# Attention scores of four heads at a time: one burst of twelve 32-row matmuls in place of four stacked 96-row ones

## The chip, the cores and the metric

The kernel runs on one core of one Trainium2 chip. The metric is the device time of one execution in microseconds (us), median of several runs. TensorE (PE in the rows) has two clock levels here, 1.2 and 2.4 GHz; the profile gives the granted clock of a stretch as a share of the full one, so 0.5 is 1.2 GHz and 1.0 is 2.4 GHz.

## The reference, cut to what matters

Four sequences of 512 tokens, 512 channels, 16 heads of 32 channels. Self-attention with projections, then causal attention on the result with a given context as keys and values, then a layer of 64 experts (each token to 8 of them), a layernorm behind each:

```
Q, K, V = split_heads(Xn @ Wq + bq), split_heads(Xn @ Wk + bk), split_heads(Xn @ Wv + bv)
scores  = einsum('bhqd,bhkd->bhqk', Q, K) / sqrt(32)      # causal: keys up to the query only
A       = softmax(scores);  AV = einsum('bhqk,bhkd->bhqd', A, V);  out = AV @ Wo + bo
x = layernorm(x + self_attention(x))
x = layernorm(x + cross_attention(x, ctx, ctx))
x = layernorm(x + experts(x))
```

Only the computation of `scores` is touched by the change, and what prepares its operands.

## The kernel before, in words

Three phases follow each other: attention (to about 1030 us of the profile), experts (to about 1640 us), final layernorm. The attention phase goes over four sequences `b`, each with a self-attention (`a` = 0) and a cross-attention (`a` = 1). An attention is 64 heads' pieces: four groups `g` of four heads `j`, and in each group four query tiles `qi` of 128 queries. I call the four heads of one query tile a **unit**; its scores have 128, 256, 384 or 512 columns (`cols = P * (qi + 1)`), so a group has units of four sizes, and there are 4 x 2 x 16 = 128 units, 32 groups and 512 head pieces.

The work of one head piece `n` passes through three engines:

- PE: a scores matmul into PSUM bank `s_bank[n % 4]` (L691);
- DVE (VectorE): adds the mask, finds the row's extreme, in place in that bank (L932, a custom reduce, then a read of the accumulator);
- ACT (ScalarE): exponential out of that bank into `probs` (L823);
- PE: transposes of `probs` into one of three ring banks (L640);
- DVE for even `n` (L939), ACT for odd `n` (L831): copies the ring bank to `probsT`;
- PE, once in a unit: the `values` matmuls of four heads in four column tiles of 32 (L710).

The order is written out: `attention_steps` yields ("scores", i), then ("probsT", i-2), and `values` of a unit behind it. Each engine runs its part of this one list in order. PE and DVE take it as it is; ACT takes it through `copies_first`, which puts ("scores", n) behind ("probsT", n-2). A scores matmul `n` waits on `exped` until the exponential of head piece n-4 is done, since that is when its bank comes free (L689: `n - 3`).

Queries and keys are kept as a high part (fp32r) and the low rest, and a product takes three terms: high x high, high x low, low x high. A head has only 32 channels, so before, the three terms of one head are stacked to 96 rows: `stack_q` holds hi, hi, lo and `stack_k` holds hi, lo, hi, and one matmul with 96 rows gives the sum. A group's q and k parts lie in `part_q_hi`, `part_q_lo`, `part_k_hi`, `part_k_lo` with the four heads at partitions 0, 32, 64, 96; DMAs copy each 32-row strip to its place in the stacks. SyncE's queue issues most (L444, `stack_group`), GpSimd's the rest (L525, `stack_share`), 24 for a group. PE's first scores of a group wait for them. Each group's k and q are made in the group before it: in the self-attention by 12 projection matmuls each (L628), in the cross-attention by four transposes each (L640), then a high part on ACT (L809, L811) and a low part on DVE (L917, L920).

## Time and profile before

| | |
|---|---|
| time, median of 3 runs | 1686.02 us (1675.59 to 1687.46) |
| time of the profiled execution | 1686.17 us |
| its span, first to last instruction | 1684.6 us |
| mean granted clock | 0.873 |
| PE busy | 1280.7 us, 76% |
| PE weight loads (PEld) busy | 1035.1 us, 61% |
| DVE busy | 1009.1 us, 60% |
| ACT busy | 900.6 us, 53% |
| GpSimd (POOL) busy | 702.0 us, 42% |
| scores matmuls, L691 | 512, 227.9 us busy, mean 463 ns |
| waits of L691 ended by DMAs of stack_q | 23.8 us (high parts) and 11.3 us (low parts) |
| ACT waiting for DVE's reduce (L823 for L932) | 166.7 us in 137 waits |
| DVE waiting for PE's scores (L932 for L691) | 126.4 us in 182 waits |
| PE waiting for ACT's exponential (L640 for L823) | 112.0 us in 116 waits |

Busy time says how long an engine had an instruction in flight; matmuls overlap, so a busy PE is not a full PE. The last three rows are waits of one engine for another in the attention phase; they name who was late. The first kind of view to read is the one by stretches of time, since the three phases have different limits.

### The profile page before, as it was taken

How to read it: one execution, taken by the hardware profiler on the slowest of the kernel's cores; microseconds unless marked ns; L12 is line 12 of the kernel's file. 1: busy time of each engine (PE TensorE's matmuls, PEld its weight loads, DVE VectorE, ACT ScalarE, POOL GpSimd, SP SyncE). 2: the span in 40 equal slices, each digit the busy share in tenths (PEclk: the TensorE clock that was granted, in tenths of full speed). 3: DMA queues.
4: the chain of work that ended last, by engine and by line, in shares of the span. 5: the costliest groups of instructions: out<-in, count | busy, mean ns of one | idle time of the engine just before them, and what ended most of it. 6: DMA issues, size and time to landing. Idle time of an engine off the chain costs nothing. (4 is left out here: it accounts for less than half of the span.)

```text
span 1684.6 us, 30684 instructions
## 1 busy us (share of the span) xinstructions
PE 1280.7 (76%) x9288; PEld 1035.1 (61%) x9288; DVE 1009.1 (60%) x2404; ACT 900.6 (53%) x2070; POOL 702.0 (42%) x698
## 2 busy tenths in 40 slices
PE   5777787778777787777777761099999999999960
PEld 4565556555456565456665541098888888888850
DVE  4364576364676364675564762077777777777746
ACT  3363563463563463563562650077777777777740
POOL 2010321720321720321721323656767767777644
PEclk9799779798879788899899875599999999999985
DMA  7230413230413230413331211379999999999968
GB/s 228 64 96 16 120 39 103 67 98 11 117 42 106 63 94 16 116 42 109 82 85 32 74 28 53 102 215 273 275 280 281 281 278 277 274 274 284 278 129 299
DMA packets 117306, 240.07 MB, mean 143 GB/s; under 512 B 27152, under 2 KB 33040, under 8 KB 117136
## 3 DMA queue, kind: packets, MB, share of 16 engines
q1 hardware_dynamic: 79568, 156.63, 30.6%
q0 software_dynamic: 37568, 81.36, 20.4%
q8 instruction: 84, 1.38, 0.3%
q14 instruction: 86, 0.70, 0.1%
HBM read 134.95 MB, written 52.63 MB: 111 GB/s over the span
## 5 line engine op out<-in xcount | busy, mean ns | idle before, releaser
L823 ACT ACTIVATE probs<-s_bank,neg_max 128x384 f32<-128x384 f32 (+3 forms) x512 | 268.0, 526 | 173.5 <-DVE neg_max L932 166.7
L640 PE MATMUL ring<-ident,probs 128*128 128x128 f32 x1280 | 272.1, 322 | 113.9 <-ACT probs L823 112.0
L1141 POOL DMA_INDIRECT residual_sum<-y,slots x128 | 240.4, 1878 | 126.6 <-ACT y L1254 107.1
L640 PEld LDWEIGHTS ring<-ident,probs 128*128 128x128 f32 x1280 | 171.4, 159 | 175.3 <-issue 85.2
L691 PE MATMUL s_bank<-stack_k,stack_q 96*128 96x384 f32 (+3 forms) x512 | 227.9, 463 | 27.5 <-DMA stack_q<-part_q_lo 11.3
L1168 PE MATMUL ps_gu<-exT_hi,gu_hi 128*128 128x256 f32 x768 | 223.5, 291 | 0.0
L1168 PE MATMUL ps_gu<-exT_hi,gu_lo 128*128 128x256 f32 x768 | 218.2, 284 | 0.0
L1168 PE MATMUL ps_gu<-exT_lo,gu_hi 128*128 128x256 f32 x768 | 218.1, 284 | 0.0
L1282 DVE TENSOR_TENSOR gu_lo<-gu,gu_hi 128x1536 fp32r<-128x1536 f32 x64 | 112.5, 1758 | 173.8 <-ACT gu_hi L1217 173.8
L932 DVE CUSTOM_DVE_ANT_0 s_bank<-s_bank,mask,least 128x128 f32<-128x128 f32 (+3 forms) x256 | 137.6, 555 | 75.3 <-PE s_bank L691 73.0
L932 DVE CUSTOM_DVE_ANT_0 s_bank<-s_bank,mask 128x128 f32<-128x128 f32 (+3 forms) x256 | 123.8, 503 | 65.4 <-PE s_bank L691 53.4
L1133 POOL DMA_INDIRECT xe<-x_and_gates,slots x128 | 141.5, 1106 | 42.5 <-issue 28.0
L691 PEld LDWEIGHTS s_bank<-stack_k,stack_q 96*128 96x128 f32 x512 | 117.0, 229 | 63.9 <-issue 31.8
L831 ACT ACTIVATE probsT<-ring 128x128 f32<-128x128 f32 (+3 forms) x256 | 111.2, 434 | 81.6 <-PE ring L640 79.7
L1162 PE MATMUL ps_x<-eident,xe 128*128 128x128 f32 x512 | 78.0, 297 | 98.4 <-DMA xe<-x_and_gates,slots 67.9
L1168 PEld LDWEIGHTS ps_gu<-exT_hi,gu_hi 128*128 128x128 f32 x768 | 149.0, 194 | 0.1
L1217 ACT ACTIVATE gu_hi<-gu 128x1536 fp32r<-128x1536 f32 x64 | 95.0, 1485 | 100.4 <-DMA gu<-in_gate_up 100.3
L1168 PEld LDWEIGHTS ps_gu<-exT_lo,gu_hi 128*128 128x128 f32 x768 | 148.3, 193 | 0.0
L1168 PEld LDWEIGHTS ps_gu<-exT_hi,gu_lo 128*128 128x128 f32 x768 | 148.0, 193 | 0.0
L587 POOL DMA_INDIRECT slot_token<-ids,slot x128 | 125.8, 983 | 41.5 <-issue 37.8
L1162 PEld LDWEIGHTS ps_x<-eident,xe 128*128 128x128 f32 x512 | 68.7, 211 | 118.4 <-issue 99.5
L939 DVE COPY probsT<-ring 128x128 f32<-128x128 f32 (+3 forms) x256 | 124.7, 487 | 13.8 <-PE ring L640 12.7
(176 smaller groups left out, 2657.3 us busy)
## 6 DMA issues: line engine op xcount, KB each, us to landing
gu<-in_gate_up SPq DMA_DIRECT2D x64, 768.0 KB, 8.3
stack_q<-part_q_hi SPq DMA_DIRECT2D x256, 64.0 KB, 2.4
dn<-in_down SPq DMA_DIRECT2D x64, 256.0 KB, 4.1
stack_k<-part_k_hi SPq DMA_DIRECT2D x192, 64.0 KB
stack_k<-part_k_lo SPq DMA_DIRECT2D x128, 64.0 KB
dn<-in_down SPq DMA_DIRECT2D x64, 128.0 KB, 5.5
stack_q<-part_q_lo POOLq DMA_DIRECT2D x80, 64.0 KB, 2.3
xin<-in_x SPq DMA_DIRECT2D x4, 1024.0 KB, 5.6
```

Source lines behind the costliest of these rows:

```text
L587: pool.indirect_dma_start(table, bass.IndirectOffsetOnAxis(ap=slot8[:, t, j:j + 1], axis=0), ids[:, t:t + 1], None, bounds_check=SLOTS - 1 ...
L640: last = nc.tensor.transpose(bank[:, P * i:P * (i + 1)], src, ident[:, :])
L691: nc.tensor.matmul(s_bank[n % 4][:, 0:cols], stack["q", buf][:, j, qi * P:(qi + 1) * P], stack["k", buf][:, j, 0:cols], start=True, stop=T ...
L823: act.activation(probs[n % PROBS][:, 0:cols], s_bank[n % 4][:, 0:cols], ACT.Exp, bias=neg_max[g % 2][:, qi, j:j + 1], scale=-1.0, accum_ou ...
L831: act.activation(probsT[n % TURNED][:, 0:cols], bank[:, 0:cols], ACT.Copy).then_inc(free, 1)
L932: dve.tensor_tensor_reduce(s, s, mask[:, S - cols:S], -SCALE, first, ALU.add, ALU.min, neg_max[g % 2][:, qi, j:j + 1]).then_inc(maxed, 1)
L939: dve.tensor_copy(probsT[n % TURNED][:, 0:cols], bank[:, 0:cols]).then_inc(free, 1)
L1133: pool.indirect_dma_start(xe[i][:, t, :], None, xg, bass.IndirectOffsetOnAxis(ap=slots[:, e, t:t + 1], axis=0)).then_inc(gathered[i], 16)
L1141: pool.indirect_dma_start(acc[e % 2], bass.IndirectOffsetOnAxis(ap=slots[:, e, t:t + 1], axis=0), y[e % 2][:, t, :], None, compute_op=ALU. ...
L1162: last = nc.tensor.transpose(ps_x[:, c, t * P:(t + 1) * P], xe[e % 4][:, t, c:D:NC_], ident[:, :])
L1168: last = nc.tensor.matmul(dst, s, m, start=(n == 0), stop=(n == len(ops) - 1))
L1282: dve.tensor_tensor(gu_lo[i][:, :, :], gu[i][:, :, :], gu_hi[i][:, :, :], ALU.subtract).then_inc(gu_lo_done, 1)
```

## The change

The stacks, their DMAs, their semaphores and SyncE's and GpSimd's part in them go. The four part buffers are doubled (`i` = unit of group parity). PE computes the scores of all four heads of a unit when it comes to the first of them: twelve matmuls with 32 rows each, head `j` at the row tile that starts at partition 32 j, straight from the parts, one term for all four heads, then the next term, each head into its own bank. The wait on `exped` is now for all head pieces before this unit (`n` instead of `n - 3`), one increment of `scored` by 4 comes on the last of the twelve, and PE, too, takes the list through `copies_first`. DVE and ACT keep their order and their work.

```diff
-        part = {(w, p): sb(f"part_{w}_{p}", [P, S], F32R) for w in "qk" for p in ("hi", "lo")}
-        stack = {(w, i): sb(f"stack_{w}{i}", [3 * DH, HG, S], F32R) for w in "qk" for i in range(2)}
+        part = {(w, p, i): sb(f"part_{w}_{p}{i}", [P, S], F32R) for w in "qk" for p in ("hi", "lo") for i in range(2)}
...
-        def wait_stacked(eng, b, w, u):
-
-            if (w, u) == LATE:
-                return
-            eng.wait_ge(stacked[w, u % 2], b * stack_count(w, 2 * NC_ - 2 + u % 2) + (stack_count(w, u) + PRIME))
-            if u in SHARED[w]:
-                eng.wait_ge(shared_stacked[w], b * (SHARE_INC * len(SHARED[w])) + SHARE_INC * (SHARED[w].index(u) + 1))
-
-        def stack_use(a, g):
-
-            u = a * NC_ + g
-            return u % 2, u // 2
+        def wait_parts_free(eng, b, u):
+
+            eng.wait_ge(scored, b * (2 * HEADS) + ((u - 1) * NT * HG + PRIME))
...
             def batch(b, last):
-                for g in range(1, NC_):
-                    stack_group(b, 0, g)
                 zero_second(b)
-                stack_group(b, 1, 0, "k")
-                stack_group(b, 1, 0, "q")
-                stack_group(b, 1, 1, "k")
-                stack_group(b, 1, 1, "q")
                 if not last:
                     load_x(b + 1)
-                for g in range(2, NC_):
-                    stack_group(b, 1, g)
-                if not last:
                     load_context(b + 1)
-                    stack_group(b + 1, 0, 0)
 
...
                     add = pool.tensor_tensor(x1[:, t, :], xin[:, t, :], bo_rows[:, :], ALU.add)
                 add.then_inc(res_ready, 1)
-                stack_share(b, 0, "k", NC_ - 1)
-                stack_share(b, 0, "q", NC_ - 1)
                 inverse_deviation(1, b * 2 + 1)
-                stack_share(b, 1, "q", 0)
-                stack_share(b, 1, "k", 1)
-                stack_share(b, 1, "q", 1)
                 for n in range(NC_):
                     if n == NC_ - 1 and not last:
                         inverse_deviation(0, b + 2)
                     masked_share(b, n)
                     divide(b, n)
-                    if n + 2 < NC_:
-                        stack_share(b, 1, "k", n + 2)
-                        stack_share(b, 1, "q", n + 2)
                 inverse_deviation(1, b * 2 + 2)
...
                 elif kind == "scores":
                     g, qi, j = n // (NT * HG), n // HG % NT, n % HG
-                    buf, k = stack_use(a, g)
+                    u = a * NC_ + g
                     if a == 0 and n == 0:
 
                         wait_freed(pe, b, ("v", 0, NT - 1))
                     if qi == 0 and j == 0:
                         for w in "kq":
-                            wait_stacked(pe, b, w, a * NC_ + g)
-                    if qi == 0 and ("q", a * NC_ + g) == LATE:
-                        pe.wait_ge(late_high[j], b * 32 + 32)
-                        pe.wait_ge(late_low[j], b * 16 + 16)
-
-                    pe.wait_ge(exped, b * (2 * HEADS) + (a * HEADS + n - 3 + PRIME))
-                    cols = P * (qi + 1)
-                    nc.tensor.matmul(s_bank[n % 4][:, 0:cols], stack["q", buf][:, j, qi * P:(qi + 1) * P],
-                                     stack["k", buf][:, j, 0:cols], start=True, stop=True).then_inc(scored, 1)
+                            wait_freed(pe, b, (w, a, g))
+
+                    if j == 0:
+                        pe.wait_ge(exped, b * (2 * HEADS) + (a * HEADS + n + PRIME))
+                        cols = P * (qi + 1)
+                        for p, (left, right) in enumerate((("hi", "hi"), ("hi", "lo"), ("lo", "hi"))):
+                            for head in range(HG):
+                                rows = slice(head * DH, (head + 1) * DH)
+                                last = nc.tensor.matmul(s_bank[head][:, 0:cols], part["q", left, u % 2][rows, qi * P:(qi + 1) * P],
+                                                        part["k", right, u % 2][rows, 0:cols], start=(p == 0), stop=(p == 2),
+                                                        tile_position=(head * DH, 0))
+                        last.then_inc(scored, HG)
                 elif kind == "probsT":
...
-            whole_program(pe, do)
+            whole_program(pe, do, copies_first(STEPS))
...
                 elif kind in "qk":
 
-                    buf, k = stack_use(a, n)
-
-                    if a or n:
-                        wait_stacked(act, b, kind, a * NC_ + n - 1)
+                    i = (a * NC_ + n) % 2
+                    wait_parts_free(act, b, a * NC_ + n)
                     wait_filled(act, b, step)
                     if a == 0:
                         bias = (bqcol if kind == "q" else bkcol)[:, n:n + 1]
-                        act.activation(part[kind, "hi"][:, :], bank[:, :], ACT.Identity, bias=bias).then_inc(part_hi, 1)
+                        act.activation(part[kind, "hi", i][:, :], bank[:, :], ACT.Identity, bias=bias).then_inc(part_hi, 1)
                     else:
-                        act.activation(part[kind, "hi"][:, :], bank[:, :], ACT.Copy).then_inc(part_hi, 1)
+                        act.activation(part[kind, "hi", i][:, :], bank[:, :], ACT.Copy).then_inc(part_hi, 1)
                 elif kind == "scores":
```

What stands in PE's order in a unit of 512 columns of the cross-attention (`s_bank` is the scores bank, `ring` the transposes' bank, `o_bank` the values' bank). Before, the scores of the second to fourth head of the unit, with the transposes between them:

```order
L640 MATMUL ring<-ident,probs 128x128 [waits freed1,exped]
L640 MATMUL ring<-ident,probs 128x128 x2
L691 MATMUL s_bank<-stack_k,stack_q 128x512 [waits exped]
L695 REGISTER_ALU
L618 REGISTER_ALU [waits exped]
L640 MATMUL ring<-ident,probs 128x128 [waits freed2]
L640 MATMUL ring<-ident,probs 128x128 x3
L704 REGISTER_ALU
L710 MATMUL o_bank<-probsT,ctxv 32x128 [waits freed2,freed1,freed0]
L710 MATMUL o_bank<-probsT,ctxv 32x128 x11
L691 MATMUL s_bank<-stack_k,stack_q 128x512 [waits exped]
L695 REGISTER_ALU
```

Now the same unit, its burst first:

```order
L605 MATMUL s_bank<-part_k_hi,part_q_hi 128x512 [waits exped]
L605 MATMUL s_bank<-part_k_hi,part_q_hi 128x512 x3
L605 MATMUL s_bank<-part_k_lo,part_q_hi 128x512 x4
L605 MATMUL s_bank<-part_k_hi,part_q_lo 128x512 x4
L553 MATMUL ring<-ident,probs 128x128 [waits freed1,exped]
L553 MATMUL ring<-ident,probs 128x128 x2
L611 REGISTER_ALU
L531 REGISTER_ALU [waits exped]
L553 MATMUL ring<-ident,probs 128x128 [waits freed2]
L553 MATMUL ring<-ident,probs 128x128 x3
L620 REGISTER_ALU
L626 MATMUL o_bank<-probsT,ctxv 32x128 [waits freed2,freed1,freed0]
```

A scores matmul stood ahead of each head's transposes; now all stand in one place, and between two such places PE has only transposes and values. `copies_first` has moved the burst from ahead of the transposes of the third head of the unit before to behind them.

DVE's order is the same in both kernels; the rows below are the changed kernel's, in the same 512-column unit from the accumulator read of its first reduce on (L845 is the reduce, then that read, L852 the copy of an even head's transposes; 384 columns are the unit before):

```order
L845 ISA neg_max 128x1
L309 REGISTER_ALU
L852 COPY probsT<-ring 128x384 [waits pv_done,filled]
L843 REGISTER_ALU
L845 ISA s_bank,neg_max<-s_bank,mask,least 128x512 [waits scored]
L845 ISA neg_max 128x1
L843 REGISTER_ALU
L845 ISA s_bank,neg_max<-s_bank,mask,least 128x512 [waits scored]
L845 ISA neg_max 128x1
L309 REGISTER_ALU
L850 REGISTER_ALU [waits filled]
L852 COPY probsT<-ring 128x512 [waits pv_done]
```

Nothing moved here: the copy of an even head of the unit before still stands behind the first reduce of the unit, and the copy of the unit's own first head ahead of its last reduce.

## Rows read from the trace of the kernel before

**Rows 1.** Busy time by stretch: first self-attention, first cross-attention; columns on top

```profile
...
core 0: us, PE busy (x) PEld busy (x) DVE busy (x) ACT busy (x) POOL busy (x), PEclk, DMA share, GB/s
49.00:144.00 95.00, 75.31 (x608) 56.51 (x607) 53.78 (x176) 55.09 (x172) 4.25 (x8) 0.88 0.27 71
175.00:256.00 81.00, 64.39 (x539) 46.89 (x539) 56.26 (x179) 52.53 (x170) 23.60 (x40) 0.77 0.29 77
...
```

**Rows 2.** Timeline of PE, expert stretch, every fp32r matmul 256 columns; start, duration

```profile
...
1302.93 0.28 PE L1168 MATMUL ps_gu<-exT_lo,gu_hi 128*128 128x256 f32 x1
...
1307.00 0.28 PE L1168 MATMUL ps_gu<-exT_hi,gu_lo 128*128 128x256 f32 x1
...
```

**Rows 3.** Groups of instructions by shape: weight loads with 96 and 128 rows

```profile
...
L1168 PEld LDWEIGHTS ps_gu<-exT_lo,gu_hi 128*128 128x128 f32 x768 | 148.3, 193 | 0.0
...
L691 PEld LDWEIGHTS s_bank<-stack_k,stack_q 96*128 96x128 f32 x512 | 117.0, 229 | 63.9 <-issue 31.8 <-ACT probs L823 15.0 <-DMA stack_q<-part_q_hi 14.5
...
```

**Rows 4.** Timeline, all engines, from the last 384-column score through a 512-column unit

```profile
...
229.17 0.84 PE L640 MATMUL ring<-ident,probs 128*128 128x128 f32 x3
...
230.63 0.76 DVE L932 CUSTOM_DVE_ANT_0 s_bank<-s_bank,mask,least 128x512 f32<-128x512 f32 x1 [0.39 <-PE s_bank L691]
...
231.56 0.69 ACT L823 ACTIVATE probs<-s_bank,neg_max 128x512 f32<-128x512 f32 x1 [0.38 <-DVE neg_max L932]
...
232.40 0.66 PE L640 MATMUL ring<-ident,probs 128*128 128x128 f32 x4
...
232.99 0.86 PE L710 MATMUL o_bank<-probsT,ctxv 128*32 128x128 f32 x24
...
233.78 0.50 PE L691 MATMUL s_bank<-stack_k,stack_q 96*128 96x512 f32 x1
...
234.12 0.60 PE L640 MATMUL ring<-ident,probs 128*128 128x128 f32 x4
...
234.47 0.76 DVE L932 CUSTOM_DVE_ANT_0 s_bank<-s_bank,mask,least 128x512 f32<-128x512 f32 x1 [0.58 <-PE s_bank L691]
...
234.83 0.60 ACT L831 ACTIVATE probsT<-ring 128x512 f32<-128x512 f32 x1 [0.60 <-PE ring L640]
...
235.32 0.68 ACT L823 ACTIVATE probs<-s_bank,neg_max 128x512 f32<-128x512 f32 x1
...
236.19 0.36 ACT L823 ACTIVATE probs<-s_bank,neg_max 128x128 f32<-128x128 f32 x1
...
```

**Rows 5.** Timeline, all engines, same group: 128-column unit start, then a 256-column unit

```profile
...
216.45 0.35 ACT L823 ACTIVATE probs<-s_bank,neg_max 128x128 f32<-128x128 f32 x1
...
222.18 0.48 DVE L932 CUSTOM_DVE_ANT_0 s_bank<-s_bank,mask,least 128x256 f32<-128x256 f32 x1
...
222.84 0.47 ACT L823 ACTIVATE probs<-s_bank,neg_max 128x256 f32<-128x256 f32 x1 [1.29 <-DVE neg_max L932]
...
223.53 0.43 PE L640 MATMUL ring<-ident,probs 128*128 128x128 f32 x2 [1.76 <-ACT probs L823]
...
224.09 0.42 DVE L939 COPY probsT<-ring 128x256 f32<-128x256 f32 x1 [0.36 <-PE ring L640]
...
226.02 0.58 ACT L823 ACTIVATE probs<-s_bank,neg_max 128x384 f32<-128x384 f32 x1
...
```

**Rows 6.** Timeline of ACT, self-attention: first exponential of 128, 256, next 128 columns

```profile
...
98.59 0.37 ACT L823 ACTIVATE probs<-s_bank,neg_max 128x128 f32<-128x128 f32 x1
...
109.19 0.47 ACT L823 ACTIVATE probs<-s_bank,neg_max 128x256 f32<-128x256 f32 x1 [1.29 <-DVE neg_max L932]
...
121.83 0.37 ACT L823 ACTIVATE probs<-s_bank,neg_max 128x128 f32<-128x128 f32 x1
...
```

**Rows 7.** Timeline of PE: the first scores matmul of the program

```profile
...
48.68 0.47 PE L691 MATMUL s_bank<-stack_k,stack_q 96*128 96x128 f32 x1 [7.96 <-DMA stack_q<-part_q_lo]
...
```

**Rows 8.** What ended the idle time of PE before L691

```profile
...
  DMA stack_q<-part_q_hi: 23.8, 23
...
  DMA stack_q<-part_q_lo: 11.3, 5
...
```

More of the change, by code:

```diff
@@ L284, in attention_phase @@
         xt_ready = sem("xt_ready")
-        stacked = {(w, i): sem(f"stacked_{w}{i}") for w in "kq" for i in range(2)}
-        late_high = [sem(f"late_high{j}") for j in range(HG)]
-        late_low = [sem(f"late_low{j}") for j in range(HG)]
-        shared_stacked = {w: sem(f"shared_stacked_{w}") for w in "kq"}
         e_ready = sem("e_ready")
@@ L514, in inverse_deviation @@
                 pool.tensor_tensor(rstd[i][:, :], var[i][:, :], power[:, :], ALU.pow).then_inc(rstd_ready[i], 1)
-            def stack_share(b, a, w, g):
-                buf, _ = stack_use(a, g)
-                pool.wait_ge(scored, b * (2 * HEADS) + ((a * NC_ + g - 1) * NT * HG + PRIME))
-                wait_freed(pool, b, (w, a, g))
-                settle(pool)
-                for j in range(HG):
-                    done = late_low[j] if (w, a * NC_ + g) == LATE else shared_stacked[w]
-                    pool.dma_start(stack[w, buf][DH * 2:DH * 3, j, :].bitcast(F32),
-                                   part[w, "hi" if w == "k" else "lo"][DH * j:DH * (j + 1), :].bitcast(F32)).then_inc(done, 16)
             def by_head(t):
@@ L772, in _ @@
             act.sem_inc(o_copied, PRIME)
-            for each in stacked.values():
-                act.sem_inc(each, PRIME)
             act.sem_inc(x2_stored, PRIME)
@@ L916, in do @@
                         bias = (bqcol if kind == "q" else bkcol)[:, n:n + 1]
-                        dve.scalar_tensor_tensor(out=part[kind, "lo"][:, :], in0=bank[:, :], scalar=bias,
-                                                 in1=part[kind, "hi"][:, :], op0=ALU.add, op1=ALU.subtract).then_inc(free, 1)
+                        dve.scalar_tensor_tensor(out=part[kind, "lo", i][:, :], in0=bank[:, :], scalar=bias,
+                                                 in1=part[kind, "hi", i][:, :], op0=ALU.add, op1=ALU.subtract).then_inc(free, 1)
                     else:
-                        dve.tensor_tensor(part[kind, "lo"][:, :], bank[:, :], part[kind, "hi"][:, :], ALU.subtract).then_inc(free, 1)
+                        dve.tensor_tensor(part[kind, "lo", i][:, :], bank[:, :], part[kind, "hi", i][:, :], ALU.subtract).then_inc(free, 1)
                 elif kind == "v":
```

32 lines of the change are left out of this document (1 added, 31 removed).

## The prediction

> **What bounds the kernel now.** I read the busy time by stretch first. In the attention phase no engine is full: in the first self-attention PE is busy 75.3 of 95 us, DVE 53.8, ACT 55.1; in the first cross-attention 64.4, 56.3 and 52.5 of 81 us [rows 1]. A busy PE has matmuls that overlap, so its 79% is not a limit by itself. Then I read the timeline of one group, engine by engine, for who starts whom. In a 512-column unit each step follows the one before by a hand-over, and every engine has gaps: DVE waits 0.39 and 0.58 us for scores, ACT 0.38 us for the reduce [rows 4]. The unit takes 4.63 us (231.56 to 236.19), and four reduces of 0.76 and two copies of some 0.6 (ACT's copy of the same size takes 0.60) on DVE would alone take 4.2. So the phase is bound by a ring of hand-overs PE, DVE, ACT, PE, and it runs well only because scores are made up to four head pieces ahead: a bank is refilled when its own exponential is done, while the other three are still being worked on. The stack DMAs matter little: 23.8 + 11.3 us of waits end with them [rows 8], of which 7.96 us are one wait, the first scores of the program [rows 7].
>
> **What the change takes away.** Those DMA waits, as far as they are not covered: the high and low parts must still be made, so of the first wait some 6 us go (7.96 less the longer first burst), and of the shorter waits at the starts of the cross-attentions, which stand next to waits for ACT and DVE anyway, I count 2 us. Sum -8 us; bounds 0 and -35. SyncE's and GpSimd's issue time goes too; nothing on the path waits for these two queues otherwise, so that is nothing. Expert and final phase keep their instructions: nothing.
>
> **What it adds: the ring is emptied at every unit.** The burst waits for the exponential of all four head pieces before it, and no reduce of the new unit can start before the last of its twelve matmuls. While the burst runs, DVE has nothing: the copy it could do stands behind the unit's first reduce in its order. So what was overlapped is now laid end to end, and I add it from starts in the rows.
>
> The burst: twelve weight loads of 128 columns and twelve matmuls. Fp32r pairs of load and matmul with 256 columns start 0.12 us apart (1302.93 to 1307.00 with 34 steps) [rows 2], so eleven more of them are 1.32 us. I take this for all sizes: for 128 and 256 columns the load is the slower part, and for 384 and 512 four matmuls on four row tiles can overlap if four heads have four loads, 0.48 us, between their turns. Then, for 512 columns: last matmul's start to reduce 0.69 (233.78 to 234.47), reduce to its exponential 0.93 (230.63 to 231.56), exponential to its transposes 0.84 (231.56 to 232.40), transposes to values 0.59, values to the next head's matmuls on PE 0.79 (232.99 to 233.78), transposes to ACT's copy 0.71 (234.12 to 234.83), copy to the last exponential 0.49, and from that 0.84 until PE may start again [rows 4]. The way is set by ACT, which must copy the second head's transposes before the fourth exponential. Sum 1.32 + 0.69 + 0.93 + 0.84 + 0.59 + 0.79 + 0.71 + 0.49 + 0.84 = **7.2 us** for a unit that took 4.63. By DVE it is about 0.2 less.
>
> For 256 columns the way by DVE is the longer: 1.32, 0.69 as above, reduce to exponential 0.66 (222.18 to 222.84), exponential to transposes 0.69, to DVE's copy 0.56, the copy 0.42, then the last reduce to its exponential 0.66 and to PE 0.69 [rows 5]: **5.7 us** for one that took 3.18 (222.84 to 226.02). For 384 columns I take the middle, 6.45. The three units of a group then take 19.3 us; they took 13.35 in the cross-attention (222.84 to 236.19) [rows 4, 5] and 12.64 in the self-attention (109.19 to 121.83) [rows 6]. That is +6.0 and +6.7 us a group; 16 groups of each kind, taken as like these two, give 96 + 107 = **+203 us**.
>
> The 128-column unit of a group took 6.39 us (216.45 to 222.84) and 10.60 (98.59 to 109.19) [rows 5, 6], as the next group's q and k are made in it. It is longer than its own ring, and the next burst can run while ACT and DVE split q. The burst's extra loads stand ahead of the k work, 1.32 at most, nothing at least; I take 0.7, in 32 units **+22 us**.
>
> **The clock.** PE's granted clock is 0.88 and 0.77 in the two stretches [rows 1]: with levels of 1.2 and 2.4 GHz, 24% and 46% of the time are at the lower one. My chain is from rows at the higher one. At the lower one three transposes take 0.84 where four took 0.66 [rows 4], 0.1 each more; with the values that makes some 1 us for the matmuls on the path of a mean unit. An estimate: 35% of 128 units, **+45 us**; bounds 0 and +128. Projections can get slower with it; not counted.
>
> Sum: 203 + 22 + 45 - 8 = +262 us on the profiled execution's 1686.17, which stands at the median (1686.02): 1948, I say **1950 us**.
>
> **A rule against the change.** Weight loads with 96 rows have mean 229 ns, those with 128 rows 193 ns [rows 3]: fewer rows do not make a load shorter, so I let each of the twelve cost a full one. The Trainium skill, "TensorE: Matmul & The Clock Gate", section "LDWEIGHTS (loading the stationary operand)", says that the time goes by the columns and that 32 rows cost what 128 do; by it the burst has the 1.32 us taken above, while loads that shrink with their rows, 32 of 128, would leave a third of that and 1840 us.
>
> **Rivals.**
>
> 1. *The loads of four row tiles run side by side.* For it: the values matmuls, on four column tiles, come at 0.86 / 24 = 0.036 us each [rows 4], though their loads have only 32 columns, which speaks against taking it over. Then eleven more pairs cost 0.39 us instead of 1.32, at least 0.93 x 128 = 119 us less: 1830. The ring is still emptied at each unit, so it stays slower. The Trainium skill, "TensorE: Matmul & The Clock Gate", section "Part 3: Packing small matmuls — row/col tiling", has loads and matmuls of different row groups overlap with starts about 4 ns apart; by that rule the time is this rival's. No row here shows a row tile.
>
> 2. *The matmuls of different row tiles do not overlap.* Then 512 and 384 columns pay for their columns: 256 columns have a step of 0.12 us, so 0.24 and 0.18, a burst longer by 11 x 0.12 = 1.32 and 0.66 us: 32 x 1.98 = +63, and about twice as much with the lower clock half of the time. 2010 to 2080.
>
> 3. *Part of the emptying is hidden.* ACT's and DVE's work on the odd and even copies fills gaps better than my chain has it, so that each of the 96 longer units loses 1.3 us less: 1950 - 96 x 1.3 = 1825; with the fast loads about 1740.
>
> 4. *It gets faster, because PE's own order is the bound.* Its place: the scores matmuls among the transposes. L691 has idle and start costs at each of four places in a unit; if PE at 79% [rows 1] sets the pace, one burst of 0.39 + 0.5 us for four matmuls of some 0.4 saves about 0.7 us in 128 units, 90 us, and the DMA waits of 35 come off: 1560. It decides if at the end of a burst the four reduces and exponentials before it are still going on. Against it: PE waits for the exponential of ACT (1.76 us [rows 5]), and the new wait is for the last of the four, so that they cannot be going on.
>
> 5. *Nothing changes*, the emptying being made up by the waits that go: 1670 to 1700. It needs fast loads and rival 3 and more.
>
> **Chances.** Forecast 0.50, rival 1 0.25, rival 2 0.10, rival 3 0.08, rival 4 0.04, rival 5 0.03. My own range for the likeliest case is 1890 to 2010, from the bounds of the clock, of the 128-column units and of the DMA waits. With rival 1 at the low end and the lower part of rival 2 at the high end, 8 in 10 lie in **1800 to 2050**. About 1% is what a measurement of this kernel can tell from no change: faster by more 0.04, within 0.03, slower by more 0.93.
>
> **What would show it.** In the changed kernel's profile: (a) the starts of the first and last of the twelve L605 matmuls of a unit 1.3 us apart in the forecast, 0.4 in rival 1, over 2 for 512 columns in rival 2; (b) the first exponentials of a 512-column unit and the next unit 7.2 us apart, of a 256-column unit and the next 5.7; (c) DVE's wait for PE's scores once a unit and long, 2 us and more, instead of several short ones, and PE's wait for the exponential ahead of L605; (d) granted clock in the attention stretches below 0.88 and 0.77; (e) expert stretch as long as before. The prediction is wrong if the burst is far from 1.3 us, if PE at the lower clock is rarer than before, or if DVE starts a unit's reduce while exponentials of the unit before go on.

## The result, and the profile after

The changed kernel takes 1867.99 us (median of 4 runs, 1866.21 to 1871.84) against 1680.8 us for the kernel before (4 runs, 1674.31 to 1687.46). The ratio is 1.109, 95% interval 1.104 to 1.114: slower by 187 us. The profiled executions have spans (first to last instruction) of 1865.3 and 1684.6 us, so 180.7 us are to be found in the traces. Forecast were 1950 us, in a range of 1800 to 2050.

The page of the changed kernel: the span, the granted clock in 40 slices (tenths), and three groups of instructions. Behind the first bar of a group stand busy time and mean ns of one, behind the second the idle time ahead of them and what ended most of it.

```profile
span 1865.3 us, 31590 instructions
...
PEclk9789767786766877966897866557999999999995
...
L735 ACT ACTIVATE probs<-s_bank,neg_max 128x384 f32<-128x384 f32 (+3 forms) x512 | 268.1, 527 | 324.4 <-DVE neg_max L845 316.8
...
L845 DVE CUSTOM_DVE_ANT_0 s_bank<-s_bank,mask,least 128x128 f32<-128x128 f32 (+3 forms) x256 | 136.3, 553 | 144.7 <-PE s_bank L605 144.7
...
L605 PE MATMUL s_bank<-part_k_hi,part_q_hi 32*128 32x384 f32 (+3 forms) x512 | 69.1, 525 | 71.0 <-ACT probs L735 63.7
...
```

The 512 exponentials cost what they did (268 us). What grew is the idle time ahead of them: 324.4 us, where the page of before has 173.5 for its L823. No engine has much more to do; each waits longer for its neighbour. DVE's wait for the scores is now one long one, and there is a new one, PE ahead of the burst (L605) for the exponential of the last head.

The timeline of the changed kernel, all engines, in the first cross-attention, from the last 384-column unit's end through a 512-column unit to the next 128-column one; it answers to [rows 4]. Start, duration, engine, line, operation; in brackets the idle time ahead and what ended it.

```profile
257.14 0.29 PEld L605 LDWEIGHTS s_bank<-part_k_hi,part_q_hi 32*128 32x128 f32 x4 [0.98 <-ACT probs L735]
257.14 0.80 PE L605 MATMUL s_bank<-part_k_hi,part_q_hi 32*128 32x512 f32 x4 [0.58 <-ACT probs L735]
...
257.74 0.64 PE L605 MATMUL s_bank<-part_k_lo,part_q_hi 32*128 32x512 f32 x4
...
258.16 0.64 PE L605 MATMUL s_bank<-part_k_hi,part_q_lo 32*128 32x512 f32 x4
...
259.00 0.76 DVE L845 CUSTOM_DVE_ANT_0 s_bank<-s_bank,mask,least 128x512 f32<-128x512 f32 x1 [3.65 <-PE s_bank L605]
...
259.93 0.69 ACT L735 ACTIVATE probs<-s_bank,neg_max 128x512 f32<-128x512 f32 x1 [2.84 <-DVE neg_max L845]
...
260.76 1.12 PE L553 MATMUL ring<-ident,probs 128*128 128x128 f32 x4 [1.13 <-ACT probs L735]
...
261.81 1.51 PE L626 MATMUL o_bank<-probsT,ctxv 128*32 128x128 f32 x24
...
263.25 1.97 PE L553 MATMUL ring<-ident,probs 128*128 128x128 f32 x8
...
264.48 0.60 ACT L743 ACTIVATE probsT<-ring 128x512 f32<-128x512 f32 x1 [1.96 <-PE ring L553]
...
264.97 0.68 ACT L735 ACTIVATE probs<-s_bank,neg_max 128x512 f32<-128x512 f32 x1
...
265.80 0.34 PE L605 MATMUL s_bank<-part_k_hi,part_q_hi 32*128 32x128 f32 x4 [0.58 <-ACT probs L735]
...
267.09 0.37 ACT L735 ACTIVATE probs<-s_bank,neg_max 128x128 f32<-128x128 f32 x1 [1.15 <-DVE neg_max L845]
...
```

Read the brackets downward: 3.65, 2.84, 1.13, 1.96, 0.58. They are the ring of the prediction, laid end to end: burst, reduce, exponential, transposes, values, transposes, ACT's copy, last exponential, next burst. No reduce or exponential of a unit begins before the last exponential of the unit before. What overlaps is what was left over: the last transposes, the copies and the values of the old unit (24 matmuls at 261.81, as 384 columns have) stand between the steps of the new one, and the values lie on the way.

Busy time by stretch of the changed kernel: the first self- and cross-attention, and 800 us of the attention phase; the second fence has that last stretch of the kernel before.

```profile
core 0: us, PE busy (x) PEld busy (x) DVE busy (x) ACT busy (x) POOL busy (x), PEclk, DMA share, GB/s
42.00:160.00 118.00, 85.59 (x730) 58.72 (x725) 53.29 (x176) 54.46 (x172) 0.00 (x0) 0.78 0.00 1
190.00:292.00 102.00, 74.44 (x656) 48.44 (x656) 54.66 (x177) 50.92 (x169) 12.44 (x17) 0.65 0.01 2
...
100.00:900.00 800.00, 595.89 (x4673) 405.64 (x4666) 381.65 (x1184) 334.35 (x1020) 130.59 (x152) 0.75 0.05 16
```

```profile
100.00:900.00 800.00, 624.26 (x4744) 460.39 (x4743) 458.63 (x1416) 403.69 (x1204) 227.60 (x308) 0.86 0.27 73
```

The first stretches answer to [rows 1]: 118 and 102 us where 95 and 81 held the same work, and the clock is down from 0.88 to 0.78 and from 0.77 to 0.65. With levels of 1.2 and 2.4 GHz, 0.65 means 70% of the time at the lower one.

**Where the time went.** These numbers go by the first exponential of each of the 128 units in both traces. From the first to the last exponential, the eight attentions sum to 686.8 us before and 879.4 after, +192.6. The program's first exponential comes at 42.72 instead of 49.74, -7.0. Some -5 lie elsewhere. Mean lengths of a unit, first exponential to the next unit's (the last of each attention, which has no next, is left out):

| columns | self, before | self, after | cross, before | cross, after |
|---|---|---|---|---|
| 128, first group | 13.65 | 11.17 | 6.14 | 3.90 |
| 128, later groups | 8.98 | 9.76 | 6.14 | 6.67 |
| 256 | 3.31 | 5.15 | 3.61 | 5.60 |
| 384 | 5.37 | 7.35 | 5.23 | 7.40 |
| 512 | 4.47 | 7.22 | 4.66 | 7.14 |

The 96 longer units bring +195.8 us, the 128-column ones -3.2.

### The profile page after: what moved, and what is told of

The parts are those of the page before. It is cut to its first block and busy times, and to the rows that moved or that the text cites. A ratio compares the mean times of both kernels' runs of the same rounds, so it can differ in the third digit from the quotient of the medians.

```text
span 1865.3 us, 31590 instructions
## 1 busy us (share of the span) xinstructions
PE 1389.6 (75%) x10312; PEld 1070.2 (57%) x10312; DVE 1003.4 (54%) x2404; ACT 892.2 (48%) x2070; POOL 634.2 (34%) x554
## 5 line engine op out<-in xcount | busy, mean ns | idle before, releaser
L553 PE MATMUL ring<-ident,probs 128*128 128x128 f32 x1280 | 320.4, 381 | 149.8 <-ACT probs L735 148.0
L735 ACT ACTIVATE probs<-s_bank,neg_max 128x384 f32<-128x384 f32 (+3 forms) x512 | 268.1, 527 | 324.4 <-DVE neg_max L845 316.8
L553 PEld LDWEIGHTS ring<-ident,probs 128*128 128x128 f32 x1280 | 200.8, 189 | 265.7 <-issue 148.4
L1054 POOL DMA_INDIRECT residual_sum<-y,slots x128 | 239.6, 1872 | 124.9 <-ACT y L1167 105.4
L845 DVE CUSTOM_DVE_ANT_0 s_bank<-s_bank,mask,least 128x128 f32<-128x128 f32 (+3 forms) x256 | 136.3, 553 | 144.7 <-PE s_bank L605 144.7
L845 DVE CUSTOM_DVE_ANT_0 s_bank<-s_bank,mask 128x128 f32<-128x128 f32 (+3 forms) x256 | 123.2, 502 | 138.2 <-PE s_bank L605 133.6
L852 DVE COPY probsT<-ring 128x128 f32<-128x128 f32 (+3 forms) x256 | 125.0, 488 | 44.2 <-PE ring L553 43.7
L605 PE MATMUL s_bank<-part_k_hi,part_q_hi 32*128 32x384 f32 (+3 forms) x512 | 69.1, 525 | 71.0 <-ACT probs L735 63.7
```

The source lines that it names most:

```text
L553: last = nc.tensor.transpose(bank[:, P * i:P * (i + 1)], src, ident[:, :])
L735: act.activation(probs[n % PROBS][:, 0:cols], s_bank[n % 4][:, 0:cols], ACT.Exp, bias=neg_max[g % 2][:, qi, j:j + 1], scale=-1.0, accum_ou ...
L845: dve.tensor_tensor_reduce(s, s, mask[:, S - cols:S], -SCALE, first, ALU.add, ALU.min, neg_max[g % 2][:, qi, j:j + 1]).then_inc(maxed, 1)
L852: dve.tensor_copy(probsT[n % TURNED][:, 0:cols], bank[:, 0:cols]).then_inc(free, 1)
L1054: pool.indirect_dma_start(acc[e % 2], bass.IndirectOffsetOnAxis(ap=slots[:, e, t:t + 1], axis=0), y[e % 2][:, t, :], None, compute_op=ALU. ...
```

## Experiments

The main theory (A): the loss is the emptied ring, that is PE's new order and a burst that waits for all four banks. Its first rival (B): the 32-row matmuls themselves and the clock that goes with them. Later runs split both further. Each time is the median of four or five executions; ratios are to the kernel before on the same chip (1680 to 1686 us), with 95% intervals.

**1. The emptied ring without row tiles.** The kernel before, its stacks and DMAs kept, four stacked matmuls in one burst after the wait for all four exponentials:

```diff
-   pe.wait_ge(exped, ... n - 3 + PRIME)
-   nc.tensor.matmul(s_bank[n % 4], ...).then_inc(scored, 1)
+   if j == 0:
+       pe.wait_ge(exped, ... n + PRIME)
+       for head in range(HG):
+           last = nc.tensor.matmul(s_bank[head], ...)
+       last.then_inc(scored, HG)
-   whole_program(pe, do)
+   whole_program(pe, do, copies_first(STEPS))
```

> The kernel before with its stacks and DMAs, but the four scores matmuls of a unit are issued together, behind a wait for all exponentials before the unit, as in the changed kernel. Theory A (the loss comes from emptying the four score banks at each unit, whatever matmuls fill them): four 96-row matmuls take as long as the measured burst of three times four overlapping ones or a little less, the stack DMAs' waits of some 35 us are back; 1860 to 1900 us. Theory B (the loss comes from the twelve small matmuls and from the row tiles themselves): near the kernel before, 1680 to 1720.

Measured: 1912.93 us, ratio 1.138 (1.132 to 1.144), a little above what theory A gave, clock of the span 0.80. So the loss, and more, comes with no row tile at all: 231 us. The clock falls here too, without 32-row matmuls. The changed kernel loses 187: some 44 us are what row tiles and the missing stacks bring together.

**2. Row tiles without the burst.** The changed kernel, each head's three matmuls at its old place, waiting for its own bank:

```diff
-   if j == 0:
-       pe.wait_ge(exped, ... n + PRIME)
-       ... for p ...: for head in range(HG): ...
+   pe.wait_ge(exped, ... n - 3 + PRIME)
+   for p ...: last = nc.tensor.matmul(s_bank[j], ...)
+   last.then_inc(scored, 1)
-   whole_program(pe, do, copies_first(STEPS))
+   whole_program(pe, do)
```

> The changed kernel without stacks and DMAs, but each head's three 32-row matmuls are issued at that head's own turn, with the wait of the kernel before (its own bank only). Theory A: the look-ahead is back, so most of the loss goes; three matmuls in place of one cost PE two more times the columns, mean 320 columns at 2.4 GHz 0.27 us a head or 137 us in all if all of it lay on the path, less the DMA waits of some 35 us: 1680 to 1770 us. Theory B: as slow as the changed kernel or slower, 1860 to 1950, since PE's work is even longer.

Measured: 2154.11 us, 1.282 (1.276 to 1.289): the slowest of all, and outside what either theory gave. Busy time by stretch, and then PE at one head (timeline of loads and of matmuls, self-attention, 256 columns; the row of 306.13 is the third matmul):

```profile
100.00:900.00 800.00, 761.79 (x3746) 506.78 (x3746) 325.46 (x953) 281.00 (x812) 113.40 (x128) 0.62 0.04 15
```

```profile
305.53 0.28 PEld L603 LDWEIGHTS s_bank<-part_k_hi,part_q_hi 32*128 32x128 f32 x1 [0.22 <-issue]
305.70 0.33 PEld L603 LDWEIGHTS s_bank<-part_k_lo,part_q_hi 32*128 32x128 f32 x1
305.92 0.33 PEld L603 LDWEIGHTS s_bank<-part_k_hi,part_q_lo 32*128 32x128 f32 x1
306.13 0.41 PE L603 MATMUL s_bank<-part_k_hi,part_q_lo 32*128 32x256 f32 x1
306.47 0.18 PEld L553 LDWEIGHTS ring<-ident,probs 128*128 128x128 f32 x1 [0.22 <-issue]
```

PE is busy 95% of the stretch: here it is the bound. The loads of one row tile start 0.17 and 0.22 us apart, and the first load after a change between row tile and full rows, at 306.47, comes only when the last matmul is all but through (0.07 us before its modelled end, 306.13 + 0.41 = 306.54), with 0.22 us of the load side idle ahead. Two new suspects came of it, the change itself and the number of matmuls, taken up in runs 8 and 9. The gathering of four heads, which empties the ring, is also what makes row tiles bearable.

**3. Bursts of two heads.** Six matmuls for two heads, a wait for two banks, the old order on PE:

```diff
-   if j == 0:
-       pe.wait_ge(exped, ... n + PRIME)
+   if j % 2 == 0:
+       pe.wait_ge(exped, ... n - 2 + PRIME)
-           for head in range(HG):
+           for head in (j, j + 1):
-   whole_program(pe, do, copies_first(STEPS))
+   whole_program(pe, do)
```

> The changed kernel, but the scores of two heads at a time: six matmuls on two row tiles, into two of the four banks, while the other two are still being read. Theory A: half the look-ahead is kept, two row tiles overlap, so the scores cost PE 1.5 times the stacked ones, and the DMA waits are gone: 1640 to 1720 us, the best of all. Theory B: half the loss stays, 1770 us or more.

Measured: 1787.91 us, 1.062 (1.055 to 1.069). Better than the change by 80 us, yet well above what theory A gave (1640 to 1720), and where theory B had it. PE is busy 700.03 of the 800 us of 100 to 900, against 595.89. Half of the emptying is gone, but twice as many changes between full rows and row tiles are there; this run does not part the two.

**4. Do only neighbours overlap?** The twelve matmuls in another order, all three of a head behind one another:

```diff
-   for p, (left, right) in enumerate(...):
-       for head in range(HG):
+   for head in range(HG):
+       for p, (left, right) in enumerate(...):
```

> The changed kernel with the twelve matmuls in another order: the three terms of head 0, then those of head 1, and so on. If row tiles overlap only between neighbours in program order (matmuls start in order), the three of one head follow each other, only the third of a head overlaps the first of the next, so a burst has 9 steps in place of 3: 6 more of 0.05 to 0.43 us, 0.8 us on average, in 128 units, +60 to +140 us: 1930 to 2010. If the chip overlapped them whatever their order, 1868 as before.

Measured: 1871.77 us, 1.113 (1.107 to 1.119), the same as the changed kernel. The order in which the twelve are written does not matter.

**5. The burst doubled.** All twelve issued twice, the second time over the first:

```diff
-   for p, (left, right) in enumerate((hi hi, hi lo, lo hi)):
+   for p, (left, right) in enumerate((hi hi, hi lo, lo hi) * 2):
```

> The changed kernel with each burst issued twice (the second overwrites the first, the sums are the same). Prices the burst: three more steps of four overlapping matmuls, 0.11 to 0.43 us each at the lower clock (128 to 512 columns), on the path of every unit. If the burst lies on the path and PE is mostly at the lower clock there: 3 x 0.27 us x 128 = +102 us, 1970. If PE gets to its higher clock by the added work, half of that or less: 1890 to 1920. If the burst is hidden: 1868.

Measured: 1867.46 us (1843.50 to 1871.85), 1.106 (1.097 to 1.115): no cost. The timeline of PE at a 512-column unit (one row for each group of four):

```profile
254.90 0.51 PE L605 MATMUL s_bank<-part_k_hi,part_q_hi 32*128 32x512 f32 x4 [0.89 <-ACT probs L735]
255.24 0.41 PE L605 MATMUL s_bank<-part_k_lo,part_q_hi 32*128 32x512 f32 x4
255.47 0.41 PE L605 MATMUL s_bank<-part_k_hi,part_q_lo 32*128 32x512 f32 x4
...
256.16 0.41 PE L605 MATMUL s_bank<-part_k_hi,part_q_lo 32*128 32x512 f32 x4
```

The doubling does lengthen the burst, by 0.69 us here (255.47 to 256.16), and by 79 us over all 128 units. But the granted clock of 100 to 900 is 0.86 instead of 0.75, the 0.86 of the kernel before, and that pays for it. So the lower clock is a part of the changed kernel's loss; an estimate, from the 79 us that cost no time and if all of them lie on the path, is some 80 of its 187 us.

**6. DVE's copy ahead of the reduce.** DVE does the copy of the last unit's transposes before it waits for the burst:

```diff
+def copy_before_burst(steps): # scores step of head 0 behind the copy of LOOK before
-   whole_program(dve, do)
+   whole_program(dve, do, copy_before_burst(STEPS))
```

> The changed kernel with one step moved in DVE's order: the copy of the third head of the unit before stands ahead of the unit's first reduce, so DVE does it while the burst runs. Theory A with the way by ACT as the longer one in the 384- and 512-column units: only units whose path goes by DVE gain, up to 0.3 to 0.7 us a unit: 1800 to 1850. If the path went by DVE in all units, a mean copy of 0.49 us in 128 units is 63 us: 1805. If nothing on DVE is on the path: 1868.

Measured: 1870.88 us, 1.115 (1.108 to 1.121): no gain. In the window 40 to 1200 DVE's wait for the scores shrinks from 278.3 to 144.8 us, and its wait for the transposes grows from 43.7 to 158.2. This copy was not what the end waited for.

**7. All four reduces first, and ACT's copies one exponential later.** The way in the prediction goes by two copies that stand ahead of the fourth reduce (DVE) and the fourth exponential (ACT). Both are put behind, and as in run 6 the copy of the third head of the unit before goes ahead of the first reduce, so that the four reduces stand together:

```diff
-   whole_program(act, do, copies_first(STEPS))
+   whole_program(act, do, copies_first_but_last(STEPS))
-   whole_program(dve, do)
+   whole_program(dve, do, copy_before_burst(STEPS, late=True))
```

> The changed kernel with three steps moved: on DVE the copy of the third head of the unit before goes ahead of the burst's first reduce and the copy of the unit's own first head behind its fourth reduce, so that the four reduces stand together; on ACT the fourth exponential goes ahead of the copy of the second head. The path of a unit is then burst, four reduces, one exponential. For 512 columns 1.3 + 0.7 + 4 x 0.67 + 0.3 + 0.8 = 5.8 us for 7.2, some 1.2 us less in a mean unit of the three longer ones and little in the 128-column one: 96 x 1.2 = -115 us, 1750. If theory A is wrong and the number of matmuls counts, no change: 1868.

Measured: 1730.13 us, 1.027 (1.019 to 1.034): 138 us under the changed kernel, with the same instructions. The timeline of a 512-column unit, its burst, four reduces, and the next burst:

```profile
233.29 0.80 PE L626 MATMUL s_bank<-part_k_hi,part_q_hi 32*128 32x512 f32 x4
...
235.08 0.76 DVE L866 CUSTOM_DVE_ANT_0 s_bank<-s_bank,mask,least 128x512 f32<-128x512 f32 x1 [1.13 <-PE s_bank L626]
...
235.75 0.76 DVE L866 CUSTOM_DVE_ANT_0 s_bank<-s_bank,mask,least 128x512 f32<-128x512 f32 x1
...
236.42 0.76 DVE L866 CUSTOM_DVE_ANT_0 s_bank<-s_bank,mask,least 128x512 f32<-128x512 f32 x1
...
237.09 0.76 DVE L866 CUSTOM_DVE_ANT_0 s_bank<-s_bank,mask,least 128x512 f32<-128x512 f32 x1
...
238.38 0.70 ACT L756 ACTIVATE probs<-s_bank,neg_max 128x512 f32<-128x512 f32 x1
...
239.24 0.33 PE L626 MATMUL s_bank<-part_k_hi,part_q_hi 32*128 32x128 f32 x4
```

From burst to burst 5.95 us instead of 8.66. The four reduces follow at 0.67 us without a gap, and the last exponential comes 5.09 us after the burst's start instead of 7.83. The detour by transposes and copy was the chain, as the prediction had it. The clock rises too, to 0.87 in 100 to 900, so the 138 us hold both, the shorter way and the clock. But run 5 had 0.86 and 1867 us: the clock without the shorter way does not bring the gain.

**8. One row tile a head, without the burst.** The kernel before with its stacks, but the matmul takes 32 of the 96 rows, so that only high times high is computed and the two small terms are left out; count and places are as before:

```diff
-   stack["q", buf][:, j, ...], stack["k", buf][:, j, ...]
+   stack["q", buf][0:DH, j, ...], stack["k", buf][0:DH, j, ...], tile_position=(0, 0)
```

> The kernel before, each head's one scores matmul on rows 0 to 31 of the stacks as a 32-row tile instead of 96 rows (only the high x high term is computed; stacks, DMAs, waits, order and the number of matmuls stay). Theory C (what made the per-head kernel slow is PE's change between full rows and a row tile, before and after each head's scores, and the lower granted clock with it): two idle times of 0.2 to 0.35 us a head that the per-head trace shows, in 512 heads, plus slower transposes: 1850 to 2000 us, clock in the attention stretches near 0.6. Theory D (it was the number of matmuls, three for one): 1685 as before.

Measured: 1922.25 us, 1.145 (1.141 to 1.149): a third of the rows costs 242 us more. PE at two heads of 512 columns, loads and matmuls:

```profile
302.70 0.28 PEld L691 LDWEIGHTS s_bank<-stack_k,stack_q 32*128 32x128 f32 x1 [0.33 <-issue]
302.70 0.79 PE L691 MATMUL s_bank<-stack_k,stack_q 32*128 32x512 f32 x1
...
303.42 0.50 PEld L640 LDWEIGHTS ring<-ident,probs 128*128 128x128 f32 x3 [0.44 <-issue]
303.42 0.90 PE L640 MATMUL ring<-ident,probs 128*128 128x128 f32 x3
...
304.25 0.28 PEld L691 LDWEIGHTS s_bank<-stack_k,stack_q 32*128 32x128 f32 x1 [0.33 <-ACT probs L824]
```

The load at 303.42 starts 0.07 us before the modelled end of the matmul of 302.70 to 303.49, the one at 304.25 0.07 us before that of those that end at 304.32. The load side is idle 0.44 us out of the row tile and 0.33 into it, and the load is then on the path. The granted clock is 0.5 in these rows, and 0.66 in 100 to 900. Where it is 1.0 the same is seen, with 0.13 us idle between the loads:

```profile
61.86 0.38 PE L691 MATMUL s_bank<-stack_k,stack_q 32*128 32x256 f32 x1
...
62.17 0.14 PEld L640 LDWEIGHTS ring<-ident,probs 128*128 128x128 f32 x1
```

The load at 62.17 comes 0.07 us before the matmul's end at 62.24; the load before it, of 61.86, took 0.18.

**9. The same number of stacked matmuls as run 2 has small ones.** The kernel before with every scores matmul issued three times, 96 rows each:

```diff
-   nc.tensor.matmul(s_bank[n % 4], ...).then_inc(scored, 1)
+   for _ in range(3):
+       last = nc.tensor.matmul(s_bank[n % 4], ...)
+   last.then_inc(scored, 1)
```

> The kernel before, each head's 96-row scores matmul issued three times (same operands and result). As many scores matmuls as the per-head kernel has, but no row tile. Theory C: two more matmuls a head of 0.05 to 0.21 us at the higher clock, 0.13 on average, part of it on the path: 1700 to 1800 us, clock 0.85 or more. Theory D: about 2150 as the per-head kernel.

Measured: 1696.22 us, 1.011 (1.006 to 1.015). 1024 matmuls more cost 16 us. Busy time by stretch, and PE at one head (timeline):

```profile
100.00:900.00 800.00, 680.48 (x5525) 533.48 (x5523) 462.49 (x1417) 409.61 (x1207) 228.25 (x308) 0.96 0.27 73
```

```profile
228.12 0.78 PE L692 MATMUL s_bank<-stack_k,stack_q 96*128 96x384 f32 x3
...
228.56 0.32 PEld L640 LDWEIGHTS ring<-ident,probs 128*128 128x128 f32 x2
...
228.74 0.38 PE L640 MATMUL ring<-ident,probs 128*128 128x128 f32 x2
...
228.85 0.47 PEld L692 LDWEIGHTS s_bank<-stack_k,stack_q 96*128 96x128 f32 x3
```

The clock is 0.96, against 0.86 before and 0.66 in run 8. And between 96 and 128 rows nothing waits: the load at 228.56 starts 0.34 us ahead of the matmuls' end at 228.90, the one at 228.85 0.27 ahead of 229.12. These rows have a granted clock of 1.0. At 0.5, in the kernel before, it is no different: its 96-row load starts 0.42 us ahead of the transposes' end at 600.06.

```profile
599.16 0.90 PE L640 MATMUL ring<-ident,probs 128*128 128x128 f32 x3
...
599.64 0.34 PEld L691 LDWEIGHTS s_bank<-stack_k,stack_q 96*128 96x128 f32 x1
```

So in run 2 it was not the count of matmuls but their rows and the changes.

**10. The burst one step earlier.** Run 7 with PE in the old order, so that the burst stands ahead of the transposes that the others put it behind; DVE's copy of the third head of the unit before, whose transposes now come after the burst, is back behind the first reduce (the cut is against the changed kernel):

```diff
-   whole_program(pe, do, copies_first(STEPS))
+   whole_program(pe, do)
-   whole_program(act, do, copies_first(STEPS))
+   whole_program(act, do, copies_first_but_last(STEPS))
-   whole_program(dve, do)
+   whole_program(dve, do, first_copy_late(STEPS))
```

> The kernel with the four reduces together (1730 us) and PE's burst one head's transposes earlier (PE takes the list as the kernel before did); DVE's copy of the third head of the unit before goes back behind the first reduce, since its transposes now follow the burst. In the trace of the 1730 us kernel PE comes 1.5 us too late to the burst of a 512-column unit. The transposes of one head, 0.3 to 0.6 us, leave the path, the copy comes on it beside ACT's longer chain: 20 to 40 us less, 1690 to 1710. If the copy counts in full: 1730 to 1750.

Measured: 1713.36 us, 1.019 (1.014 to 1.023), slightly above what was expected. It has the lowest median with row tiles, though its interval overlaps that of run 7, and it is still slower than the kernel before.

**11. PE's order alone.** The kernel before with one edit, every matmul, stack and wait kept:

```diff
-   whole_program(pe, do)
+   whole_program(pe, do, copies_first(STEPS))
```

> The kernel before with one edit: PE takes the list through copies_first, so a head's scores matmul stands behind the transposes of the head two before it. Control for the stacked burst, which had this and the gathered scores and wait at once. Theory A (emptying the banks at each unit is the cost): each head's scores come one head's transposes later, 0.11 to 0.45 us, where three heads are in flight; 1690 to 1740 us, so that at least three quarters of the 230 us of the stacked burst are the gathering and its wait. Rival (the order is what costs): 1800 to 1900.

Measured: 1801.41 us, 1.068 (1.065 to 1.071): 116 us for the order alone, twice what the upper end of theory A left for it (1690 to 1740). What ended DVE's idle time at its reduce (us in total, times, longest), window 40 to 1200, of this run and then of the kernel before:

```profile
DVE s_bank L932 <- PE s_bank L691: 268.2, 337, 8.3
```

```profile
DVE s_bank L932 <- PE s_bank L691: 126.4, 182, 7.9
```

The old order has a head's scores ahead of the transposes of two heads back, the new one behind them, and those transposes wait for ACT. So every head's scores come later, and DVE's waits are 337 against 182. The granted clock of 100 to 900 falls as well, from 0.86 to 0.78. The prediction did not price PE's order by itself.

**12. The old order in the changed kernel.** The converse, with the gathered burst kept:

```diff
-   whole_program(pe, do, copies_first(STEPS))
+   whole_program(pe, do)
```

> The changed kernel with PE's order of the kernel before: the burst stands ahead of the transposes of the third head of the unit before instead of behind them. The kernel before lost 119 us by the opposite move. Theory A (in a burst the wait for all four exponentials decides, and the transposes of the third head are done while PE waits for the fourth): no gain, they only come later, 1860 to 1885 us. Rival (PE's order costs here what it cost there): 1750.

Measured: 1884.56 us, 1.119 (1.116 to 1.123): 17 us slower than the change. The order is worth something only while heads have their own waits; once the burst waits for all four, an earlier place brings PE only to the wait sooner.

**The sum of it.** Each against its own runs of the kernel before: +116 us with the new order on PE (run 11), +231 with one gathered burst and its wait for all as well (run 1), +187 with row tiles in place of stacks and DMAs. So the order costs 116 us, the gathering 115 on top of it, and the row tiles with the missing stacks give 44 back. The two losses don't add in any order: gathered with the old order (run 12) the loss is 202 us, so the gathering with its wait for all is enough for the whole of it. Each of these numbers holds a share of the lower clock (0.78, 0.74, 0.75 and 0.72 in 100 to 900 for runs 11 and 1, the changed kernel and run 12), which only run 5 prices.

## Why the prediction was right or wrong

- **The emptied ring: right, and it is what makes the loss, with the clock that falls along with it.** Each hand-over of the chain is there in its order, and the four that end or begin at ACT's exponentials came out within a hundredth: reduce to exponential 0.93 (0.93 in the working), exponential to transposes 0.83 (0.84), copy to last exponential 0.49 (0.49), and from it to the burst 0.83 (0.84). Run 1 brings the loss without row tiles, run 7 takes most of it away with them.
- **The burst: wrong.** The forecast took twelve serial loads, 1.32 us from first to last, and gave rival 1, in which they run side by side, half its chance. The first group of four loads takes 0.29 us in all, so loads and matmuls of different row tiles run side by side. The three groups of four follow 0.23 to 0.34 us apart at the higher clock (run 5: 254.90 to 255.47, 0.57 in all), 0.42 to 0.60 at the lower (257.14 to 258.16, 1.02), and for 128 columns 0.28 in all (265.80 to 266.08). A single 32-row load is hardly shorter than a full one: median 182 to 187 ns in the changed kernel, against 190 with 96 rows and 192 with 128 in the kernel before. The 229 ns of [rows 3] are no price of 96 rows: that mean holds loads at the lower clock, up to 351 ns. The conclusion on one load's length was sound and answered the wrong question. The Trainium skill, "TensorE: Matmul & The Clock Gate", section "Part 3: Packing small matmuls — row/col tiling", has loads and matmuls of different row groups overlap. The trace agrees: four loads lie in 0.29 us where, at the same clock, one alone takes 0.28 (run 8, 302.70). The next group of four matmuls, on the same tiles, comes 0.23 to 0.60 us later.
- **The clock: right in sign, too small.** It was forecast below 0.88 and 0.77, and is 0.78 and 0.65. The +45 us was priced at the old clock, and run 5 has some 80 for it. In the 512-column unit above, the PE steps transposes to values, values to transposes, transposes to copy take 1.05, 1.44 and 1.23 us, where the chain from the rows at the higher clock had 0.59, 0.79 and 0.71: +1.63, and last matmul to reduce 0.84 for 0.69. So in this unit (8.66 from burst to burst, 7.2 forecast) the shorter burst, -0.30, was more than eaten up by the clock. That is also why rival 1 with its 1830 us was not met either, though 1868 lies nearer to it than to 1950.
- **The 96 longer units: +248 forecast with the clock, +195.8 measured.** Per group of three, 19.7 and 20.1 us were measured against 19.3 and 1 for the clock. Close; but 256 columns (5.15 and 5.60) were below the 5.7, 384 (7.35 and 7.40) above the 6.45. Some of the rest is in the starting point: the 12.64 us of the one self-attention group [rows 6] were low against the mean of 13.15. And the eight last units of an attention, counted like the others, grew by 5.4 us together: they have no next burst to wait for.
- **The 128-column units: +22 forecast, -3.2 measured.** The first of each attention fell by 2.5 and 2.2 us, 19 us in all, the others rose by 16. The missing stacks are not the reason: run 1 keeps them, and there the first ones are 11.18 and 4.35 us, nearly what the changed kernel has (11.17 and 3.90), while with the order alone (run 11) they are 13.30 and 6.00. So the gain comes with the gathered burst; how, no run shows. The -8 of the stack waits was right in size, the program's start alone gave 7.0.
- **A cost was missed.** The changes between full rows and row tiles, with 0.22 to 0.44 us of idle load side each and a load that nothing hides, were not in the sum. In the changed kernel there are two for each unit, 256 in all; what they cost it is not shown apart. Runs 2, 3 and 8 have more of them. The Trainium skill, "TensorEngine Tiling (Array Packing)", section "Key Properties", says that changing the tiling mode drains TensorE; the rows of runs 2 and 8 agree, with the numbers just given.

So the 1950 us came from one mis-sized term, the burst (0.57 to 1.02 instead of 1.32), one with the wrong sign (the 128-column units), and a clock term too small, which made up for part of them. Of the 81 us between forecast and measurement 52 lie in the longer units and 25 in the 128-column ones. Of the readings named at its end, (a) failed: 1.02 or 0.57 us where 1.3 stood. (b) came out in number, 7.16 us for 512 columns (259.93 to 267.09), but by luck: the 7.2 was summed from burst to burst, and that took 8.66; between first exponentials it is 1.50 less, since the next unit, of 128 columns, gets from its burst to its first exponential in 1.29 us where this one took 2.79. The others held: (c) DVE's single wait of 3.65 us and PE's ahead of L605, (d) the clock, (e) 690 us from the last attention to the end, against 685 before.

## What to carry over

Before gathering several matmuls into one burst, write down what each of their banks waits for now: a wait for the last of four turns four overlapping hand-overs into one chain, and its price (187 to 231 us in the three kernels with a full burst, the lower clock included) is read from the timeline, not from busy shares. If a burst must be, look for what stands ahead of its last reader on the other engines: moving three copies out of that way gave 138 us here. Look at what each order gives the next engine before moving anything: PE's order alone cost 116 us. And matmuls on 32 rows, one row tile at a time between full ones, lost 242 us here even with a third of the terms (run 8).

## What the runs showed of the hardware

- At a change between 32-row and 128-row operands the next load starts only 0.07 us before the modelled end of the matmuls before it, after 0.22 to 0.44 us of idle load side at the lower clock and 0.13 at the higher (runs 2 and 8); between 96 and 128 rows, in the rows shown with run 9, it starts 0.27 to 0.42 us before that end.
- Loads on four different row tiles run together (0.29 us for four where one takes 0.28, at the lower clock); on the same tile the next one starts 0.17 and 0.22 us later (run 2). The order in which the twelve matmuls of a burst are written made no difference (1872 and 1868 us).
- The granted clock did not follow PE's busy share: in 100 to 900 us it was 0.62 with PE busy 95% (run 2), 0.66 with 91% (run 8), 0.96 with 85% (run 9), 0.86 with 73% (run 5), and 0.75 with 74% (the changed kernel). The two lowest are the kernels in which one 32-row tile works at a time. Whether the rows in use or the short stops at the changes bring it down stays open: no run has the one without the other.
- Superfluous matmuls were free or nearly so: 1536 more cost nothing in run 5, 1024 more 16 us in run 9, both with a higher granted clock than without them (0.86 for 0.75, 0.96 for 0.86).
